# A four-layer graph network in which scatters, gathers and key matching move between engines, and pair blocks are copied into strip order

### Which function is being tuned?

```python
def gat(x, prob, W, Wt, a_src, a_trg, a_tp, b, Wskip):            # twice: 8 heads, then 1
    proj = (x @ W).reshape(N, H, F)
    score = leaky_relu((proj * a_src).sum(-1)[src] + (proj * a_trg).sum(-1)[dst]
                       + ((prob @ Wt).reshape(-1, H, F) * a_tp).sum(-1), 0.2)
    e = exp(score - score.max())
    att = e / (segment_sum(e, dst)[dst] + 1e-16)
    return elu(segment_sum(proj[src] * att[:, :, None], dst) + skip + b)
def gcn(x):                                                       # three layers, then a linear one
    agg = segment_sum((x @ W)[src] * norm, dst)
    tau = relu(agg + self_norm * (x @ W) + bs)
    g = tanh(segment_sum((tau[src] - tau[dst]) ** 2, src) / out_cnt)
    return (1 - g) * x + g * tau
def attend(x):                    # edge_attr_256 as two rows of 128 per edge, to both ends
    return concat(segment_softmax_sum(edge_rows, (edge_rows * x[ends]).sum(-1)), x) @ W + b
def filt(x): return x + (segment_sum(weight * x[src], dst) / degree) @ W_mix
for layer in (gat_twice, gcn, attend, filt): x = x + layer(relu(layernorm(x)))
```

### What was edited?

In the sort ScalarE makes 11 of 14 columns of the third copy and VectorE the rest; 165 records are scattered there instead of 235, and in pair counting one per group instead of two until none is left. ScalarE issues the stores of every odd group's third block, up to now GpSimd's. GpSimd gathers 26 groups of head rows ahead (every fourth one), from group 92 of pair counting on; the other 78 groups are gathered directly in the first attention pass. There ScalarE matches the keys, as relu(1 - |key - row|), instead of VectorE. The second attention pass copies the pair blocks, DRAM to DRAM, into two arrays in strip order, 50 copies of 800 KB on SyncE's queue between the loads of keys, and the convolution layers read strips from these. Eight groups of edge rows that were fetched at the end of the first attention pass are fetched in the passes of the third layer, four in each.

```diff
-FETCH = {"heads": 36, "heads late": NG - 36, "gat": 8, "linear": 8, "target": 4, "source": 33, "attention": 36, "attention late": 29}
-HOLD = {"heads": 8, "heads late": 4, "gat": 4, "linear": 6, "target": 4, "source": 6, "attention": 4, "attention late": 4}
-FIRST = {"heads": 0, "heads late": 36, "gat": 0, "source": 8, "attention": 143, "attention late": 179}
+FETCH = {"heads": NG // 4, "linear": 8, "target": 4, "source": 33, "attention": 40, "attention late": 33}
+HOLD = {"heads": 8, "linear": 6, "target": 4, "source": 6, "attention": 4, "attention late": 4}
+FIRST = {"heads": 0, "source": 0, "attention": 135, "attention late": 175}
 LAG = 2
...
+    def at(self, k):
+        return self.first + k
     def gather_tile(self, pool, k, q):
-        n = self.first + k
+        n = self.at(k)
         slot, turn = k % HOLD[self.kind], k // HOLD[self.kind]
...
         eng.wait_ge(self.landed[slot], 16 * G * (turn + 1))
-        eng.dma_start(self.group(self.first + k), self.held[:, slot]).then_inc(self.put[slot], 16)
+        eng.dma_start(self.group(self.at(k)), self.held[:, slot]).then_inc(self.put[slot], 16)
...
+    def at(self, k):
+        return 4 * k + 3
     def index(self, n, t):
...
 NI = 1024
+HEADS_FROM = 92
+TILES = G
 BW = NT + NT % 2
...
             for chunk in range(CHUNKS) for c in range(chunk * CH[side], (chunk + 1) * CH[side], CB)]
+def by_scalar(k):
+    return k * 11 // 14
...
                                         ALU.mult).then_inc(self.weighed, 1)
+            m = by_scalar(k)
+            nc.vector.tensor_tensor(halves(W.prod[:, i % 2, m:k, 2, :]), halves(W.ohp[:, i % 2, m:k, :]),
+                                    W.xk[:, 2, c0 + m:c0 + k, :].unsqueeze(2).to_broadcast([P, k - m, HALF, 2]),
+                                    ALU.mult).then_inc(self.weighed, 1)
             if i == 0:
...
             act.wait_ge(self.ohp_made, i + 1)
-            for j in range(k):
+            for j in range(by_scalar(k)):
                 last = nc.scalar.activation(W.prod[:, i % 2, j, 2, :], W.ohp[:, i % 2, j, :], ACT.Copy,
...
             pe.wait_ge(self.ohq_made, i + 1)
-            pe.wait_ge(self.weighed, 2 * i + 2)
+            pe.wait_ge(self.weighed, FIELDS * (i + 1))
             pe.wait_ge(self.third, i + 1)
...
-SCATTERED = {"sort": 235, "norm": 15, "linear": 28, "b": 11, "save": 6, "itemsa": 14, "itemsb": 62}
+SCATTERED = {"sort": 165, "norm": 15, "linear": 28, "b": 11, "save": 6, "itemsa": 14, "itemsb": 62}
...
             V.stt(W.x3[:, 0:n], locf[:, 0:n], float(HI), W.f[1][:, 0:n], ALU.mult, ALU.add)
+            V.link(v.tensor_copy(W.xk[:, 2, 0:n, :], pairs_of(W.x3[:, 0:n])))
             dve.wait_ge(others_loaded, 2 * 16)
...
             V.ts(W.x3[:, t], W.x3[:, t], 1.0, ALU.add)
+            V.link(v.tensor_copy(W.xk[:, 2, t, :], pairs_of(W.x3[:, t])))
             V.link(v.tensor_copy(f[0][:, t], C.nt["D"][:]))
...
         counts = [(s, t, min(CB, T - t)) for s in range(2) for t in range(0, T, CB)]
-        COUNT_FROM, COUNT_EVERY, TERMS_AT = 8, 4, 60
+        COUNT_FROM, COUNT_EVERY, TERMS_AT = 8, 4, 144
         block = ph.block()
...
                 if G.done < EDGE_COLUMNS:
-                    G.scatter(pool, 2)
+                    G.scatter(pool, 1)
                     if G.done == EDGE_COLUMNS:
                         G.records_in(pool)
-                for k in range(g * FETCH["heads"] // NG_ITEMS, (g + 1) * FETCH["heads"] // NG_ITEMS):
-                    heads.step(pool, k)
-            store_items(pool, lambda g: (3,) if g % 2 == 0 else (2, 3), fetch)
+                from_here = NG_ITEMS - HEADS_FROM
+                for k in range(max(g - HEADS_FROM, 0) * TILES * FETCH["heads"] // from_here,
+                               max(g + 1 - HEADS_FROM, 0) * TILES * FETCH["heads"] // from_here):
+                    heads.step_tile(pool, k // TILES, k % TILES)
+            store_items(pool, lambda g: (3,), fetch)
             heads.finish(pool)
...
         def _(act):
+            act.wait_ge(C.pairs_cleared, 16 * KEPT_STRIPS)
+            at = {}
+            def store_third(g):
+                act.wait_ge(kept[1], g + 1)
+                rows = C.pairs[bass.ds(at[g], STRIP), :].rearrange("(p i) n -> p i n", p=P)[:, 0, :]
+                act.dma_start(rows, blk[:, g % KB, 2, :]).then_inc(stored[2][g % KB], 16)
+            def load_places(g):
+                regs = [act.alloc_register(f"third{g}_{k}") for k in range(KB)]
+                act.load(regs, places[0:1, 2 * NG_ITEMS + g:2 * NG_ITEMS + g + KB])
+                for k, r in enumerate(regs):
+                    at[g + k] = act.snap(r, donate=True, min_val=0, max_val=(STRIPS - 1) * STRIP - 1)
             for g in range(NG_ITEMS):
...
                                    p_b[g % 2][:, 2 * h:2 * h + 2, :]).then_inc(kept[h], 1)
+                if g % 2 == 0 and g:
+                    store_third(g - 1)
+                if g % KB == 0:
+                    load_places(g)
+            store_third(NG_ITEMS - 1)
...
-def load_key_rows(sp, loc, rowb, loaded, used):
+def load_key_rows(sp, C, loc, rowb, loaded, used):
...
+    strips = ((C.by_target, target_strips(C)), (C.by_source, source_strips(C)))
+    def lay_out(o, j):
+        to, frm = strips[o]
+        sp.dma_start(to[bass.ds(j, 1)], frm[bass.ds(j, 1)]).then_inc(C.laid_out, 16)
     for u in range(U):
         issue(0, u)
+    for o in range(2):
+        lay_out(o, NT - 1)
     with sp.Fori(1, NG // U) as i:
...
             issue(i, u)
+            if u % 2:
+                lay_out(u // 4, (i - 1) * 2 + u // 2 % 2)
+    sp.wait_ge(C.laid_out, 16 * 2 * NT)
...
         rows_loaded = [ph.sem(f"rows_loaded{u}") for u in range(U)]
+        if stored:
+            below = ph.sb("below", [P, 1])
+            away = ph.sb("away", [P, 2, GS], BF16)
+            below_ready, apart = ph.sem("below_ready"), ph.sem("apart")
         block = ph.block()
-        landing = 16 if stored else 16 * G
+        def is_stored(n):
+            return stored and n % 4 == 3
+        def landed(i, u):
+            if not stored:
+                return i * (16 * G) + 16 * G
+            return sum(16 if is_stored(n) else 16 * G for n in range(u, i * U + u + 1, U))
         if stored:
-            heads = HeadFetch(nc, C, ph, table, "heads late")
-            attr = AttrFetch(nc, C, ph, a, "gat", FIRST["gat"])
             @block.gpsimd
             def _(pool):
-                for k in range(FETCH["heads late"]):
-                    heads.step(pool, k)
-                for k in range(FETCH["heads late"] - LAG, FETCH["heads late"]):
-                    heads.store(pool, k)
-                for k in range(FETCH["gat"]):
-                    attr.step(pool, k)
-                heads.all_stored(pool)
-                attr.finish(pool)
+                for n in range(NG):
+                    i, u = n // U, n % U
+                    if is_stored(n):
+                        continue
+                    if i:
+                        pool.wait_ge(msg_ready, nth(i - 1, u))
+                    for k in range(G):
+                        t = n * G + k
+                        pool.indirect_dma_start(g[:, u, k, :], None, table,
+                                                bass.IndirectOffsetOnAxis(ap=C.head_index[:, t:t + 1], axis=0)
+                                                ).then_inc(gathered[u], 16)
...
                     sp.dma_start(rowb[:, u, :], keys).then_inc(rows_loaded[u], 16)
-                    if i:
-                        sp.wait_ge(msg_ready, nth(i - 1, u))
-                    if n >= FIRST["heads late"]:
-                        heads.wait_stored(sp, n)
-                    sp.dma_start(g[:, u], head_group(C, n)).then_inc(gathered[u], 16)
+                    if is_stored(n):
+                        if i:
+                            sp.wait_ge(msg_ready, nth(i - 1, u))
+                        sp.dma_start(g[:, u], head_group(C, n)).then_inc(gathered[u], 16)
         else:
...
             def _(sp):
-                load_key_rows(sp, C.loc32, rowb, rows_loaded, oht_ready)
+                load_key_rows(sp, C, C.loc32, rowb, rows_loaded, oht_ready)
...
+                if stored:
+                    return
                 dve.wait_ge(rows_loaded[u], i * 16 + 16)
...
                 link = Chain(dve, chain, nth(i, u, LINKS) - LINKS)
-                dve.wait_ge(gathered[u], i * landing + landing)
+                dve.wait_ge(gathered[u], landed(i, u))
                 dve.wait_ge(strg_done, nth(i, u))
...
+            def turn_keys(n):
+                i, u = n // U, n % U
+                act.wait_ge(rows_loaded[u], i * 16 + 16)
+                nc.scalar.activation(away[:, n % 2], rowb[:, u], ACT.Abs, bias=below[:], scale=1.0).then_inc(apart, 1)
+                act.wait_ge(apart, n + 1)
+                if i:
+                    act.wait_ge(strg_done, nth(i - 1, u))
```

(19 more changed lines are left out.)

### What does the profiler show before the change?

How to read it: one execution, slowest core, us unless ns; L and a number is a source line. 1 busy time by engine, 2 the same in 40 slices (tenths; PEclk the granted TensorE clock), 3 DMA queues, 4 the chain that set the end, 5 groups by cost and what they waited for, 6 DMA issues and landing times. The chain is left out here.

```text
span 5171.1 us, 76773 instructions
## 1 busy us (share of the span) xinstructions
PE 3127.4 (60%) x19683; PEld 2366.0 (46%) x19684; DVE 3333.1 (64%) x10456; ACT 1289.7 (25%) x3822; POOL 3233.7 (63%) x4033
## 2 busy tenths in 40 slices
PE   4552327776885266661676676678588788624443
PEld 1221226554774155551533533535577777523333
DVE  7875468776996577775464464465788788654443
ACT  2663016661110011110000000000266566400000
POOL 4887778987876277763176177174177677137774
PEclk7876659985555555555877877879899899855555
DMA  9000026767775244443967978965166567112222
GB/s 364 18 3 3 20 64 196 203 196 216 226 222 138 59 100 102 102 77 71 182 164 171 176 164 178 169 160 129 36 167 169 142 172 168 54 34 52 53 53 45
DMA packets 925260, 648.54 MB, mean 125 GB/s; under 512 B 588787, under 2 KB 820861, under 8 KB 921213
## 3 DMA queue, kind: packets, MB, share of 16 engines
q1 hardware_dynamic: 808460, 394.26, 31.0%
q0 software_dynamic: 116464, 250.40, 19.3%
HBM read 439.15 MB, written 205.20 MB: 125 GB/s over the span
## 5 line engine op out<-in xcount | busy, mean ns | idle before, releaser
L524 POOL DMA_INDIRECT records<-graph_r,graph_addr x391 | 500.9, 1281 | 193.5 <-issue 175.1
L1157 POOL DMA_INDIRECT fild_g<-table,fild_ring x416 | 395.9, 952 | 266.9 <-ACT fild_ring L1171 140.5
L1157 POOL DMA_INDIRECT gatBp_g<-table_head,gatBp_ring x416 | 412.8, 992 | 231.9 <-issue 125.9
L1221 PE MATMUL fild_ps<-fild_g,fild_oh 128*128 128x128 f32 x832 | 213.2, 438 | 351.6 <-DMA fild_g<-table,fild_ring 222.3
L1132 ACT CAST pairs_blk<-pairs_p_b 128x512 f16<-128x512 f32 x512 | 284.7, 587 | 343.8 <-PE pairs_p_b L1112 236.4
L1110 PE MATMUL pairs_p_b<-pairs_blk,pairs_oh 128*128 128x256 f16 x1024 | 274.9, 296 | 144.6 <-ACT pairs_blk L1132 126.9
L1221 PEld LDWEIGHTS fild_ps<-fild_g,fild_oh 128*128 128x128 f32 x832 | 185.2, 327 | 379.5 <-DVE fild_oh L1272 212.9
L163 POOL DMA_INDIRECT gatAp_held_heads_late<-table_heads,gatA_head_index x272 | 291.2, 1070 | 96.9 <-issue 82.2
L1087 DVE TENSOR_TENSOR pairs_oh<-iota,graph_keys 128x1536 bf16<-128x1536 bf16 x256 | 240.8, 956 | 137.4 <-PE pairs_p_b L1112 130.3
L1284 DVE TENSOR_TENSOR fil_agg<-fil_agg,fild_ps 128x128 f32 x416 | 119.6, 287 | 293.7 <-PE fild_ps L1221 248.4
L438 ACT ACTIVATE sort_prod<-sort_ohp,h_now 128x128 f16<-128x128 f16 x816 | 241.4, 387 | 178.5 <-DVE sort_ohp L412 178.5
(11 more groups left out here) (850 smaller groups left out, 9447.8 us busy)
## 6 DMA issues: line engine op xcount, KB each, us to landing
gcnw_strip<-pairs SPq DMA_DIRECT2D x150, 800.0 KB, 7.7
pairs<-gatA_skip SPq DMA_DIRECT2D x27, 1600.0 KB, 40.4
pairs<-pairs_blk SPq DMA_DIRECT2D x640, 64.0 KB
gatAp_g<-head_rows SPq DMA_DIRECT2D x104, 272.0 KB, 2.9
gatAp_rowb<-loc SPq DMA_DIRECT2D x104, 256.0 KB, 3.8
gatBp_rowb<-loc SPq DMA_DIRECT2D x104, 256.0 KB, 3.4
attD_g<-attrD SPq DMA_DIRECT2D x104, 256.0 KB, 4.2
attS_g<-attrS SPq DMA_DIRECT2D x104, 256.0 KB, 4.3
```

Source lines behind the costliest of these rows:

```text
L524: self.nc.gpsimd.indirect_dma_start(self.records, bass.IndirectOffsetOnAxis(ap=self.addr[:, c:c + 1], axis=0), self.r[:, c, :], None, boun ...
L1157: pool.indirect_dma_start(rows(u, k), None, table, bass.IndirectOffsetOnAxis(ap=ring[:, u, k:k + 1], axis=0)).then_inc(gathered[u], 16)
L1221: last = nc.tensor.matmul(at(k), oh[:, k, :], rows[:, k, :], start=True, stop=True)
```

### How fast was the old version?

| | |
|---|---|
| time, median of 3 runs | 5169.03 us (5159.72 to 5176.06) |
| time of the profiled execution | 5172.74 us (span 5171.1 us) |
| busy | VectorE 3333.1, GpSimd 3233.7, TensorE 3127.4, ScalarE 1289.7 us |
| hardware-generated DMA | 808460 packets, 394.26 MB |
| GpSimd scatters of records (L524) | 391, mean 1281 ns, 193.5 us idle before them |
| GpSimd gathers of head rows in pair counting (L163) | 144, mean 1186 ns, 43.8 us idle before them |
| gathers of the second attention pass (L1157) | 416, mean 992 ns |
| matching of keys in the first attention pass (VectorE, L1385) | 104, 49.9 us |
| strip loads of the convolution layers | 150 of 800.0 KB, median 7.7 us to landing |

### Did it help?

Faster: a run takes 3.0% less time than it did.

The changed kernel takes 5011.79 us in the median of four runs (4994.35 to 5023.68) against 5166.32 us of the kernel before on the same chip: a ratio of 0.9697, 95% interval 0.9659 to 0.9734, 154.5 us less. The profiled execution took 5002.73 us (span 5001.1 us), 170.0 us less than that of before; runs of this one kernel lie up to 29 us apart, so stages are compared by the traces.

What follows compares the result with a forecast made beforehand. GpSimd was taken to bound three changing stages: sort, pair counting and, after the change, the first attention pass. Terms -40 - 25 - 40 + 25 - 71, about -150 us, gave 5020 us, range 4950 to 5110.

Steps and rivals of the forecast that it cites:

- Convolution layers, -71 us: Convolution target passes: strips load in long runs, so TensorE's 23.5 us wait per pass goes, three times: -71 us.
- Second attention pass, +25 us: Second attention pass: the fifty copies fit in free DMA time, but 416 gathers get dearer, about +25 us.
- fuller DMA engines make a gather dearer, 1.07 us against 0.99: Second attention pass: with the copies running, each of 416 gathers takes 1.07 us instead of 0.99, about +25 us.
- Sort, -40 us: Sort: with 165 scatters VectorE's 45.2 us wait for GpSimd goes, less some added VectorE work: net about -40 us.
- Pair counting, -25 us: Pair counting: GpSimd, the busiest engine, has its work fall from about 484 us to about 457: -25 us.
- First attention pass, -40 us: First attention pass: VectorE loses 50 us of key matching, GpSimd's 312 gathers then bound it at 430 us: -40 us.
- The way to a slower kernel: Second attention pass: copies costing 10 us of all DMA engines make it 735 us, +190, whole 5183 us; slower 0.06.

### Why was the prediction right, and where its terms were not?

The main cause of the 154.5 us (170.0 between the two profiled executions) is two things. TensorE no longer waits for strips in the convolution layers, 70 us; and work was taken off GpSimd where its queue of transfers ends a stage, up to the first attention pass (53 us) and behind that pass (25 us). Without the copies the kernel took 5064.3 us instead of 5011.8, and the three target passes together 297.5 us instead of 228.4. With the third block's stores put back on GpSimd alone it took 5048.2 us, and the first pass's exponentials began 45.8 us later. The remaining 24 us or so come from the first attention pass, where VectorE is the bound. The forecast, 5020 us, was close also by luck: two terms missed by 22 and 24 us to opposite sides, and the sort and the first pass gave 9 us more each than forecast.

- **Convolution layers, -71 us: right.** The target passes gave 69.6 us (298.0 to 228.4 us from first to last matmul), and a target pass waited 3.6 us for strips where it had waited 23.5. Strips in runs of 256 bytes came at 215 GB/s with a DMA share of 1.24, strips in long runs at 300 GB/s with 0.89, and the hardware-generated queues moved 515,660 packets instead of 808,460. The Trainium skill's page "DMA: Bandwidth & Descriptors", section Specifications, asks for transfers of at least 512 bytes for line rate; these rows agree. The source passes kept TensorE full before and after (137.1 and 135.9 us in the first layer), as forecast.
- **Second attention pass, +25 us: wrong, it was +1.0.** The step that failed is "fuller DMA engines make a gather dearer, 1.07 us against 0.99" (which by these figures would be 33 us for 416 gathers, not 25). With the DMA share up from 0.41 to 0.77 the gathers took 999 ns, before 992, and the pass 538.5 us, before 537.5. The 1.07 us came from the first pass of the kernel before, and there VectorE made them: the 128 gathers of 272 that began while VectorE ran one of its two 128x512 instructions with two inputs took 1201 ns, the other 144 took 954, at a DMA share of 0.77 to 0.80 in most stretches. In the second pass the others took 949 ns both at 0.41 and at 0.77.
- **Sort, -40 us: the wait went, but it was mostly no gain of its own.** VectorE's wait of 45.2 us behind the sort fell to 0.55 and the next phase began 49.3 us sooner. With 235 records in the sort again that phase began 32.1 us later and pair counting was 28.2 us shorter; the whole took 5003.6 us, no more than the changed kernel. The forecast booked a move of work between two stages of one engine as a saving. The other 17.2 us stayed with 235 scatters, which took 1289 ns each instead of 1364. The move also went too far: in the changed kernel GpSimd sat idle for 83.0 us at the end of the sort, time for about 50 scatters of 1.31 us and 0.30 us of issue time (an estimate), which pair counting then had to carry.
- **Pair counting, -25 us: measured -3.4.** The forecast let GpSimd's sum of work end the stage. That bound was right, the size was not: GpSimd's rows there add up to 485 us before and 482 after, against the 457 that I had reckoned with the mean times of before. Gathers now issued one at a time between stores took 1302 ns, not 1186. What pays for the 70 scatters moved into this stage is the 128 stores given to ScalarE: with them back on GpSimd the stage took 501.5 us instead of 459.1. The ten groups of head rows (40 gathers and 10 stores) no longer fetched there took work off GpSimd too; what that was worth was not tried by itself.
- **First attention pass, -40 us: right in size, -49.4** from its first instruction to the second pass's first sum, **but not in cause.** The forecast had VectorE lose 50 us of key matching and GpSimd's gathers then bound the pass. VectorE stayed the bound: it waited for gathers 1.0 us in 350. With the keys back on VectorE the 406.0 us of the groups became 419.7, so the keys gave about 14 us of the 50, as VectorE then paused between its running sums (13.5 us in 350). The pass before took 435.3 us at the same pace per group as with the keys back (4.07 us); the 15.6 us between them are VectorE's waits of 15.2 us, near the end of the pass before, for rows of keys that were loaded on the same queue as the stored groups. The end gave 25 us: before, GpSimd fetched eight groups of edge rows until 1670 us while VectorE waited 30.1 us. With them put back VectorE waited 35.0 us and the second pass began 30 us later. The start lost 5 us, as the first gathers now fall into the pass.
- **The way to a slower kernel** that I named, copies of 10 us each on all DMA engines, did not come: the pass took as long with the copies as without them (538.5 and 538.2 us).

### What carries over to other kernels?

Where one engine's queue ends several stages in a row, add up its work over all of them: a wait that goes in one stage comes back in the next unless the work leaves the engine. Look also at whether the relieved engine then idles: here it did, for 83.0 us. An engine without idle time need not set the pace: in the first attention pass GpSimd and VectorE were both full, and only the waits told that VectorE led. Copying data once into the order in which it is then read three times cost nothing here, in a stage that another engine paces and that leaves DMA capacity free; look at the DMA share and at who ends the waits there first. Take the transfers that an engine issues behind a pass's last use out of that pass, since a barrier turns them into idle time of all engines.

### What did the runs show that was not expected?

The time that GpSimd needs for one and the same kind of transfer isn't constant. It followed neither the DMA load nor VectorE's busy time, but which VectorE instruction was running when the transfer began. In the changed kernel's first attention pass 101 of the 312 gathers began while VectorE ran one of its two 128x512 TENSOR_TENSOR instructions with both inputs in SBUF (lines 1254 and 1493); they took 1101 ns on average, the other 211 took 944. With the key matching back on VectorE 99 gathers took 1236 ns and 213 took 952. In the second pass 94 took 1142 ns and 322 took 949 before; with the copies running 85 took 1195 and 331 took 949. The timeline of the changed kernel, and then of the one with the matching on VectorE:

```profile
1401.45 0.69 DVE L1254 TENSOR_TENSOR gatAp_oh<-iota_row,recD 128x512 f32<-128x512 f32 x1
1401.88 1.08 POOL L1404 DMA_INDIRECT gatAp_g<-table_heads,gatA_head_index  x1 [0.31 <-issue]
1403.26 0.94 POOL L1404 DMA_INDIRECT gatAp_g<-table_heads,gatA_head_index  x1 [0.30 <-issue]
...
1401.98 0.68 DVE L1489 TENSOR_TENSOR gatAp_msg<-gatAp_g,gatAp_msg 128x512 f32<-128x512 f32 x1
1402.23 1.26 POOL L1404 DMA_INDIRECT gatAp_g<-table_heads,gatA_head_index  x1 [0.30 <-issue]
1403.79 0.95 POOL L1404 DMA_INDIRECT gatAp_g<-table_heads,gatA_head_index  x1 [0.30 <-issue]
```

In both the long gather ends about 0.82 us after VectorE's instruction. In the changed kernel's first pass that holds for all 99 gathers longer than 1.04 us (0.81 to 0.89 us), in pair counting, with VectorE's wide two-input instructions there, for 55 of 57. So in the first pass the mean of a gather is a result of VectorE's pace and no cause of it; where GpSimd paces the stage, the longer gathers cost time. VectorE's busy time does not tell this: in the sort VectorE was busy for more of the time with 235 scatters in the changed kernel than before (321.0 against 304.5 us of 360), and the scatters were shorter (1289 against 1364 ns). The Trainium skill's page "GPSIMD Engine Reference", section Specifications, has GpSimd share its SBUF interfaces with VectorE, with contention for VectorE's instructions in a 2-port performance mode or with two inputs in SBUF; the rows agree, and no run here shows that the interfaces are the reason.
